# Starting the second layer's copies, unpackings and chunks in other ticks of a two-layer GNN kernel

**Trace summary.** The page is one execution under the profiler, slowest core; times in us unless marked ns, Lnnn a source line. Parts: engine busy times, 40 slices in busy tenths (PEclk is TensorE's granted clock), DMA queues, the critical chain, the costliest instruction groups (busy, mean ns, idle before and its releaser), DMA issues. The chain is left out here.

```text
span 1037.2 us, 24556 instructions
## 1 busy us (share of the span) xinstructions
PE 865.0 (83%) x8790; PEld 696.5 (67%) x8790; DVE 666.7 (64%) x2279; ACT 532.4 (51%) x535; POOL 647.4 (62%) x652
## 2 busy tenths in 40 slices
PE   2226889899796989879998994788899999999994
PEld 1113667678474766758766782676788888888883
DVE  5999788888787869779899777677212221222223
ACT  6911625454516344356362716825667666666641
POOL 2068777777777777767773004777777777766500
PEclk9997799999889889989999996898999999999997
DMA  6354868788869587799796233122566866866511
GB/s 170 127 158 125 250 199 246 223 247 242 239 173 277 163 238 208 209 258 262 204 274 179 76 113 111 48 84 62 152 196 178 237 205 176 234 189 170 172 37 36
DMA packets 230510, 185.32 MB, mean 179 GB/s; under 512 B 18994, under 2 KB 206962, under 8 KB 230388
## 3 DMA queue, kind: packets, MB, share of 16 engines
q1 hardware_dynamic: 206702, 138.54, 45.6%
q0 software_dynamic: 20480, 41.98, 14.7%
q10 hardware_dynamic: 3206, 3.20, 1.1%
HBM read 143.88 MB, written 39.77 MB: 177 GB/s over the span
## 5 line engine op out<-in xcount | busy, mean ns | idle before, releaser
L833 POOL DMA_INDIRECT rows_space<-h_rows,idx x640 | 641.6, 1002 | 338.4 <-issue 191.7
L1560 PE MATMUL p_all<-x_space,space 128*128 128x256 bf16 x4500 | 562.4, 277 | 18.9 <-ACT x_space L948 14.1
L1560 PEld LDWEIGHTS p_all<-x_space,space 128*128 128x128 bf16 x4500 | 446.6, 100 | 86.6 <-ACT x_space L948 20.2
L948 ACT ACTIVATE x_space<-space 128x2176 bf16<-128x2176 uint8 x180 | 348.9, 1976 | 38.2 <-PE p_all L1560 22.7
L1209 DVE TENSOR_TENSOR space<-space,p_all 128x238 f32 x516 | 203.2, 394 | 57.9 <-PE p_all L1492 49.7
L1492 PE MATMUL p_all<-hot_space 128*128 128x238 bf16 x516 | 141.1, 288 | 89.9 <-DVE space L1209 76.3
L1187 DVE TENSOR_SCALAR hot_space<-iota_code,code_tab,val_tab 128x238 bf16<-128x238 bf16 x516 | 177.9, 345 | 0.0
L931 ACT ACTIVATE u_sb<-p_all 128x257 f32<-128x257 f32 (+2 forms) x89 | 28.2, 317 | 231.8 <-PE p_all L1505 226.4
L1492 PEld LDWEIGHTS p_all<-hot_space 128*128 128x128 bf16 x516 | 57.4, 114 | 127.3 <-DVE hot_space L1187 106.6
L1285 DVE SCALAR_TENSOR_TENSOR y<-p_all,met,mean 128x128 f32<-128x128 f32 x100 | 30.2, 343 | 139.1 <-ACT mean L971 138.6
L1505 PE MATMUL p_all<-rows_space,hot_space 128*32 128x129 f32 (+1 forms) x2844 | 113.7, 295 | 3.7 <-DMA rows_space<-h_rows,idx 2.4
(11 more groups left out here) (142 smaller groups left out, 509.9 us busy)
## 6 DMA issues: line engine op xcount, KB each, us to landing
rows_space<-in_edge_attr SPq DMA_DIRECT2D x260, 192.0 KB
count_units<-space SPq DMA_DIRECT2D x24, 1088.0 KB, 8.9
space<-count_units SPq DMA_DIRECT2D x24, 1088.0 KB, 9.1
rows_space<-h_rows,idx POOLq DMA_INDIRECT x640
h_in<-h_rows SPq DMA_DIRECT2D x50, 128.0 KB
e_in<-e_sums SPq DMA_DIRECT2D x50, 128.0 KB
h_rows<-x_space SPq DMA_DIRECT2D x5, 640.0 KB, 3.3
e_sums<-acc SPq DMA_DIRECT2D x25, 128.0 KB, 3.5
```

The source lines that it names most:

```text
L833: pool.indirect_dma_start(out=to[:, q, :], out_offset=None, in_=h_dram[layer][:, :], in_offset=bass.IndirectOffsetOnAxis(ap=idx[:, s, q:q ...
L948: act.activation(piece_sb[:, n % PIECES, 0:g, half * UNIT_C:(half + 1) * UNIT_C], packed_u8[:, 0:g, at:at + UNIT_C, r], ACT.Copy).then_inc ...
L1560: ins = nc.tensor.matmul(p_prod[mg % 2], h_parts[:, part, GT * r + g, :], piece_sb[:, n % PIECES, g, :], start=(r == 0 and i == 0), stop=( ...
```

**Timings so far.**

| what | us |
|---|---|
| median of 3 runs | 1039.08 (1038.85 to 1042.69) |
| the profiled execution's own time | 1039.1 |
| its span in the profile | 1037.2 |
| TensorE (PE) busy | 865.0 |
| VectorE (DVE) busy | 666.7 |
| ScalarE (ACT) busy | 532.4 |
| GpSimd (POOL) busy | 647.4 |

**Computes.**

```python
def _layer(h, edge_feats, src, dst, deg, iso, Wn, Ws, Wi, num_nodes):
    msg = (h[src] + edge_feats) @ Wn.T
    agg = jax.ops.segment_sum(msg, dst, num_segments=num_nodes)
    agg = agg / jnp.maximum(deg, 1.0)[:, None]
    self_msg = jnp.where(iso[:, None], h @ Wi.T, h @ Ws.T)
    x = agg + self_msg
    return jnp.where(x >= 0, x, RRELU_SLOPE * x)
...
h = jnp.maximum(_layernorm(x, axis=-1), 0.0)
h = _layer(h, edge_feats, src, dst, deg, iso, Wn0, Ws0, Wi0, num_nodes)
h = _layer(h, edge_feats, src, dst, deg, iso, Wn1, Ws1, Wi1, num_nodes)
return x + h
```

**Modification.** The upper parts of h of layer 1's steps 0 to 2, and both halves of the unpackings of the first two pieces of its first block, are emitted in layer 0's ticks behind its last product. In layer 1 the chunks begin in tick 4 in place of 8, the parts of h in tick 0 in place of 1, and products of the first block stand no earlier than the tick in which the last part of h that they need is made.

```diff
--- before.py
+++ after.py
@@ -131,6 +131,9 @@
     STEP_ORDER = ([0, 1, 2, 3, 4], [0, 1, 3, 2, 4])
     PART_WORK = [(0, 0), (1, 0), (0, 1), (2, 0), (1, 1), (3, 0), (2, 1), (4, 0), (3, 1), (4, 1)]
 
+
+    EARLY_HI, EARLY_UNPACK = 3, 2
+
     def steps_for(r):
 
         return (2, 4, 5)[r]
@@ -141,7 +144,7 @@
         p.c0 = CHUNK0[layer]
         p.n_chunks = CHUNK0[layer + 1] - p.c0
 
-        p.t0 = 8 * layer
+        p.t0 = 4 * layer
         until = p.t0 + p.n_chunks
         pe, dve = Line(14, 2, p.t0, until), Line(16, 8, p.t0, until)
         first_b = MIXED_B[0] if layer else 0
@@ -154,7 +157,7 @@
         p.event0 = event0
         p.e0 = e0
         p.block0 = block0
-        p.parts_at = {(1 + (1 if layer else 3) * i): w for i, w in enumerate(PART_WORK)}
+        p.parts_at = {(i if layer else 1 + 3 * i): w for i, w in enumerate(PART_WORK)}
         for t in p.parts_at:
             dve.full[t] += 15
 
@@ -231,6 +234,14 @@
         p.unpack_at, p.product_at, p.block_end = {}, {}, {}
         piece_end, unpacked = {}, {}
         n_u, n_p, done, free, t = 0, 0, 0, 0, 0
+        if layer:
+            unpacked, n_u = {n: -2 for n in range(EARLY_UNPACK)}, EARLY_UNPACK
+
+        def parted(n):
+
+            m, r = p.pieces[n]
+            return max(u for u, (k, half) in p.parts_at.items() if half and k < steps_for(r)) if layer and m == 0 else 0
+
         while n_p < len(p.pieces):
             m = p.pieces[n_u][0] if n_u < len(p.pieces) else 0
             pace = 1 if layer and m == 0 else 2
@@ -242,7 +253,7 @@
                 free = t + 2 * pace
                 n_u += 1
             quota = max(0, pe.room - 3 - int(pe.load(t))) if t < until + 2 else 12
-            while quota and n_p < len(p.pieces) and unpacked.get(n_p, t) + 2 <= t:
+            while quota and n_p < len(p.pieces) and unpacked.get(n_p, t) + 2 <= t and t >= parted(n_p):
                 size = product_size(p.pieces[n_p][1])
                 take = min(quota, size - done)
                 p.product_at.setdefault(t, []).append((n_p, done, done + take))
@@ -256,6 +267,15 @@
                     n_p, done = n_p + 1, 0
             t += 1
         p.product_ticks = max(t, until + 2)
+
+
+        p.next_hi_at, p.next_unpack_at = {}, {}
+        if not layer:
+            t = max(p.block_end.values()) + 2
+            p.next_hi_at = {t + k: k for k in range(EARLY_HI)}
+            t = max(t + 4, counted(final_group(mixed_b), DENSE[1]) + LAG + 2)
+            p.next_unpack_at = {t + (n if n < 2 else n + 2): (n // 2, n % 2) for n in range(2 * EARLY_UNPACK)}
+            assert max(p.next_unpack_at) < p.product_ticks
         assert p.unpack_at and (not layer or max(t for t, todo in p.unpack_at.items() if (2, 1) in todo) < p.t0)
 
 
@@ -978,7 +998,12 @@
                     for t in range(plan.ticks):
                         if layer:
                             for k in [k for u, (k, half) in plan.parts_at.items() if not half and max(u - 2, 0) == t]:
-                                part_of_h(layer, 0, k)
+                                if k >= EARLY_HI:
+                                    part_of_h(layer, 0, k)
+                        if t in plan.next_hi_at:
+                            part_of_h(1, 0, plan.next_hi_at[t])
+                        if t in plan.next_unpack_at:
+                            unpack(1, *plan.next_unpack_at[t])
                         if t in plan.parts_at and not plan.parts_at[t][1]:
                             part_of_h(layer, 1, plan.parts_at[t][0])
                         if t == min(plan.unpack_at):
```

**Effect.** New time over old: 0.9948, so faster.

| | before | changed |
|---|---|---|
| median of 5 runs, us | 1041.24 (1038.85 to 1042.69) | 1033.13 (1032.92 to 1035.69) |
| ratio, with its 95% interval | | 0.9948 (0.9929 to 0.9968) |
| profiled execution, its own time, us | 1039.1 | 1035.69 |
| its span, us | 1037.2 | 1033.8 |
| busy PE / DVE / ACT / POOL, us | 865.0 / 666.7 / 532.4 / 647.4 | 868.3 / 666.1 / 532.5 / 647.0 |

The account below looks back on a forecast made before the run. The prediction took layer 1's gathers to set the end until their last landing, then TensorE's products: 1039.1 - 5.2 = 1033.9 us, with a little lost 1034.2 us, range 1030.5 to 1039.

Parts of the forecast that it names:

- Forty-eight more products stand in front of the event that waits: Layer 1: chunks four ticks sooner, 12 products a tick, put 48 more before the landing; 5.2 us less to do after.
- TensorE pays for them by idling less: Layer 1, before the landing: about 2 us less wait for the first unpacked piece, 3 us from four product-free chunk ticks.
- The gathers set the end until that event, so what is merely sooner buys nothing: Layer 1's gathers run back to back on POOL; work merely sooner before about 751 us buys nothing.
- Unpacking early shortens little: TensorE's 12.61 us wait for the first unpacked piece shrinks about 2 us, as VectorE's lower parts of h follow unchanged.
- ACT has room for both copies ahead of the last store: Layer 0's end: upper parts, 3.6 us, fit 3.46 us idle; two unpackings, 3.91 us, fit 4.50; gathers start as before.
- The three block stages behind the last product stay, and so does the tail: Kernel's end, behind the last product: the three block stages and the tail were to stay.
- the sum (1039.1 - 5.2, and a little lost): Whole kernel: 1039.1 - 5.2 = 1033.9 us; with a little lost, 1034.2 us.
- its three outcomes: Whole kernel: faster by over 0.5%, chance 0.44; within 0.5%, 0.46; slower, 0.10.

**Why the prediction was right.**

The main cause of the measured gain is that TensorE idles 6.6 us less in the first 117 us of layer 1, and fills the time with 48 products (of counts with h) that stood later in its program before. That stretch runs from the first gather of layer 1 to the seventh event, TensorE's sum over the seventh group of gathered rows and the last place where it waits for gathered rows. Before, the stretch was 117.10 us with TensorE busy for 92.55; now it is 115.67 us with TensorE busy for 97.72. The rest of the products then takes 255.29 us in place of 260.53, and the tail behind the last product 25.46 in place of 25.14: 1.43 + 5.24 - 0.32 = 6.35 us of layer 1 in the two profiles, and 0.9948 of the time (0.9929 to 0.9968) on record.

- *Forty-eight more products stand in front of the event that waits, worth 5.2 us.* Exactly so: 630 against 582, and 5.24 us off a stretch in which TensorE has no gap. The number follows from the chunks' tick (their step in the plan) alone: all three kernels with chunks in tick 4 took 255.28 or 255.29 us from that event to the last product, all three with tick 8 took 260.52 or 260.53.
- *TensorE pays for them by idling less, 2 us at the first product and 3 us where ticks with a chunk and no products fall away.* The first product came 1.76 us sooner after the first gather. Between 695 and 707 us, where the kernel before has chunks and hardly a product, the waits for VectorE's additions of counts into the ring fell from 6.2 us to 2.5 us. Both terms were of the right size. A third was not in the prediction: TensorE's wait behind its first products fell from 4.81 us to 2.60 us. With the smaller waits, some of which grew, it makes 6.6 us.
- *The gathers set the end until that event, so what is merely sooner buys nothing.* Right about the earlier start by itself: with the chunks put back to tick 8 and all early copies kept, TensorE began as early, waited 4.99 us for gathered rows, and the kernel took 0.9988 (0.9964 to 1.0011) of the time before. But the gathers were no firmer bound than TensorE: with half of layer 1's gathers left out the kernel before took 0.9994 (0.9972 to 1.0017), the changed kernel 0.9942 (0.9913 to 0.9971), so the change was worth as much without those gathers. And the event itself came 1.43 us sooner after the first gather, which the prediction had at nothing: the last gather ahead of it was issued 109.77 us after the first in place of 110.15, and its rows landed 5.76 us after its start in place of 6.82. Whether the change did that, one profile of each kernel does not show.
- *Unpacking early shortens little.* This step missed the larger effect, which lay behind the unpackings: the clearing of the ring's first block comes after its third unpacking, and the counts of chunks in tick 4 can't be added before it. With nothing early and chunks in tick 4 VectorE's first add waited 11.40 us for that clearing, and the kernel took 1.0023 (1.0008 to 1.0038) of the time before. In the changed kernel the clearing begins 6.9 us after the first gather, before it began after 20.1 us. So neither half of the change is worth the gain alone. Whether the early upper parts or the early unpackings matter more was not separated.
- *ACT has room for both copies ahead of the last store.* It had: the three upper parts took 3.59 us, 0.1 us more than the idle time that they were to fit into, 0.69 us of idle time was left ahead of the last mean, and from the mean ahead of the copies to the first gather it took 14.23 us in place of 14.21.
- *The three block stages behind the last product stay, and so does the tail.* The stages stay, the tail does not. Its first multiplication with the weights starts 2.32 us after the last product in all three kernels with chunks in tick 4, and 0.70 or 0.71 us after it in all three with tick 8, because TensorE there now waits for VectorE's `y`. So 1.6 us of the gain are lost, a term that the prediction had at nothing. That the whole tail differs by only 0.32 us in these two profiles is chance.

The mechanism was right; that the sum (1039.1 - 5.2, and a little lost) came so near is in part luck, since the two terms that it lacks, 1.43 us gained and 1.62 us lost, nearly cancel. The most likely of its three outcomes was a change within 0.5% (0.46, against 0.44 for faster by more); 0.52% measured, with an interval from 0.32 to 0.71%, does not tell these two apart.

**What to carry to other kernels.**

Where engines run fixed programs side by side, work moved forward pays at the next point at which two chains meet only if it changes what is left behind that point; count the instructions on either side of it rather than the microseconds at the start. Before moving a consumer forward, follow every buffer that it writes to the instruction that frees it: here the clearing, not the data, held the earlier chunks when the copies were not moved with them, and an assertion in the plan already stated that order. Work that is moved forward can also uncover a wait at the other end: here the tail took 1.6 us back. When one part of a kernel varies from run to run, compare stretches that begin at a common event: here that brought 0.01 us of agreement where whole executions differed by several us.

**What the runs showed of the hardware that was not expected.**

TensorE's granted clock was lower where it had gaps. Between 700 and 710 us of the span the kernel before kept TensorE busy for 5.36 of 10 us at a granted clock of 0.57; the changed kernel, with fewer waits there, 9.76 us at 0.83:

```profile
700.00:710.00 10.00, 5.36 (x42) 3.19 (x43) 8.84 (x30) 6.08 (x5) 7.61 (x8) 0.57 0.27 81
```

```profile
700.00:710.00 10.00, 9.76 (x89) 7.56 (x90) 9.02 (x30) 7.27 (x6) 7.56 (x9) 0.83 0.29 80
```

In the variant with chunks in tick 4 and nothing early the clock fell in the 10.35 us gap: nine products took 1.15 us just before it, at a granted clock of 1.00, and 2.13 us just after it, at 0.50:

```profile
651.58 1.15 PE L1585 MATMUL p_all<-x_space,space 128*128 128x256 bf16 x9
...
663.23 2.13 PE L1585 MATMUL p_all<-x_space,space 128*128 128x256 bf16 x9
```

The Trainium skill ("TensorE: Matmul & The Clock Gate", What's actually happening) gives two states, 1.2 and 2.4 GHz, with the lower one for an idle array; the trace agrees with 0.50 and 1.00 of full speed.

From the tail's first multiplication with the weights to the end TensorE has the same 60 matmuls in all six kernels. That part took 22.49 us (granted clock 0.81) to 24.44 us (0.76), with 23.14 us at 0.66 between them, so the mean clock alone does not order them. So a difference of up to 2 us between two single profiles in that part is not put down to the change here.

POOL's row of a gather is mostly 0.94 us long, but the rows of the seventh group's last gather landed 6.82 us after the start of its row before and 5.76 us after it in the changed kernel. In those two stretches the DMA engines were busy for 0.98 and 0.97 of the time. The Trainium skill ("Perfetto Trace Analysis", DMA Instruction — SWDGE (GPSIMD)) says that such an instruction ends in the profile when its descriptors are written, not when the data has moved; the trace agrees with these landings.
